# The last quarter of the next image's row transform, moved behind the last turn of the convolution

## The chip, the cores and the metric

The kernel runs on one core of a Trainium2 chip, in one launch. The metric is the device time of that core in microseconds, the median of a few executions. TensorE is called PE here, VectorE DVE, ScalarE ACT, GpSimd POOL and SyncE (the queue that issues the transfers) SP.

## What is computed

Sixteen images of 64 channels of 128x128, fp32, go through two layers. Each normalises its input over groups of channels and adds a convolution of the normalised image to it:

```python
def reference(x, conv_w, conv_b, bias, weight_re, weight_im):
    # layer 0: a 3x3 convolution (one column of weights for all three taps across)
    # plus the first 16x16 frequencies of an FFT of the image, mixed over channels and taken back
    v = _gn(x)
    conv_out = conv_general_dilated(v, w2d, padding=1) + conv_b
    x_fft = fftn(v, axes=(2, 3))[..., :16, :16]
    out_fft = einsum('bcxy,kcxy->bkxy', x_fft, k_fft)
    x = x + ifftn(out_fft, s=(H, W)).real + conv_out + bias
    # layer 1: tiles of 10x10 (8 kept), a 2-D transform of each, a product over channels
    # for every frequency, and the transform back
    v = _gn(x)
    tiles -> (Xre, Xim);  Y = X * (weight_re + i weight_im), summed over channels
    return x + inverse(Y)[..., 1:9, 1:9]
```

`_gn` is a group norm of 32 groups without gain: mean and variance of two channels over the whole image.

## The kernel before

One image is two 64x128 halves, one in each half of the 128 partitions (`xr[u]`). There are 8 trips of 2 images (`u` is 0 or 1), so 16 images, all written out; `more` is true for the 15 images that have another one behind them. Nothing is scheduled: every engine runs a list written by hand, and semaphores tie the lists together. PE's list is `image` (L1220), and it works on two images at once: on layer 0 and 1 of image u, and, in pieces put between, on the Fourier part of layer 0 of image u+1.

The stretch around the change, by engine:

- **PE, convolution** (`convolve`, L1041). Eight turns j = 0 to 7, each of two fills of a bank: taps (L1057, L1065) and waves, the Fourier part put back (L1072). Between turns stand the four quarters of the next image's row transform, `rows_ahead`: quarter q is `rows_dft` (one tiny product that opens the bank, L952, and 16 products, L956) and, from the second on, the transposes of the quarter before, `rows_dft_transposed` (four, L969). Before the change they stand behind the turns 0, 2, 4 and 6.
- **PE, behind the last turn.** The transposes of the last quarter (L969), six fillers (`keep_busy`, L943: products of the identity with itself whose result nobody reads), three of the sixteen products of the column transform (`columns_dft`, L978), then the small product of the statistics of layer 1 (`mean`, L937), then the other thirteen columns, then the tile transposes of layer 1 (`tiles`, L1123) and the transform of the tiles (L1144). One fp32 product of fillers and columns is two MATMUL records, one transpose is one.
- **DVE.** For each fill of the convolution it adds the bank to the image (L634) and takes statistics (L639); behind the last one it aggregates (L573) and writes what `mean` reads (L574). From `mean`'s result come variance (L581), scale and shift (L589 to L592), the first normalised rows (L645, L647), and `gather`, which lays out the tiles (L662) that PE's L1123 waits for.
- **ACT**, strictly in the order of its list: out of the bank of each quarter (L772), out of its transposes (L779), and only behind the last quarter's L779 the square root of layer 1 (L765, `root`), the normalised rows (L819, L821), the columns' result (L789), and then the tiles' copies (L836), which L1144 waits for.
- **POOL** normalises the rest of the rows in bands (L499, L507); the part of the buffer that held the next image's row transform is written only after the columns are done.

PE's waits at the places of interest: `rows_dft_transposed` waits for ACT's copy of that quarter (`a_done`), the columns for the last L779 (`b_done`), `mean` for DVE's L574, the tiles for `gather`. The row transform's image chunks come by SP's queue into buffers that the last quarter shares with the first.

Of the kernel before, what the change touches and what calls it, by code (L numbers as in the profile page):

```python
# [13 lines left out]
TRUNC = 16  # L14
# [10 lines left out]
CONV_FILLS = ROWPAIRS // 4  # L25
# [123 lines left out]
def conv_preact_kernel(nc, x, p_w, q_w, cw, conv_b, bias, c_ident, c_ident16, c_gmean, c_fwd,  # L149
# [11 lines left out]
    with ctx:  # L161
# [3 lines left out]
        def sem(name):  # L165
            return ctx.enter_context(nc.semaphore(name))
# [54 lines left out]
        ps = [ctx.enter_context(nc.psum_tensor(f"ps{b}", [P, 512], f32)) for b in range(4)]  # L221
        pw = [ctx.enter_context(nc.psum_tensor(f"pw{b}", [P, 2, 512], f32)) for b in range(2)]
        wide = [pw[b // 2][:, b % 2, :] for b in range(4)]
# [31 lines left out]
        conv_full, conv_done = sem("conv_full"), sem("conv_done")  # L255
# [19 lines left out]
        DVE_ROWS, ACT_ROWS = 3, 4  # L275
        TOP = DVE_ROWS + ACT_ROWS
        PADS = 31
        BUSY, BEFORE_MEAN = 6, 3
        LAST = TRIPS - 1
        COMBINED_AFTER, MIXED_AFTER = 3, 9  # L280
        Z_DMAS = 4
# [1 line left out]
        def upto(it, u, per_image, k=0):  # L283


            return it * (U * per_image) + (u * per_image + k)
# [39 lines left out]
        def box_order(it, u):  # L326

            return BOX_ORDER if it or u else FIRST_ORDER
# [110 lines left out]
        def steps_to(it, u, n):  # L439

            return 2 * (n + 1) + sum(m <= n for m in pad_chunks(it, u)) + max(0, n + 1 - DVE_BOXES)
# [491 lines left out]
        def _(pe):  # L933
            def mean(it, u, n):

                pe.wait_ge(stat_ready, upto(it, u, 2, n + 1))
                pe.matmul(ps[1][:, 0:3 * MEMBERS], gmean[:, 0:P], apiece[n][:, :, :].rearrange("p m s -> p (m s)"),  # L937
                          start=True, stop=True).then_inc(stat_mean, 1)

            def keep_busy(count, bank):  # L940

                for _ in range(count):
                    pe.matmul(bank[:, 0:P], ident[:, :], ident[:, :], start=True, stop=True)  # L943
# [18 lines left out]
            def rows_dft_transposed(it, u, quarters):  # L962

                for q in quarters:
                    pe.wait_ge(a_done, upto(it, u, 4, q + 1))
                    if q >= 2:
                        pe.wait_ge(b_done, upto(it, u, 4, q - 1))
                    for cc in range(4):
                        ins = pe.transpose(wide[2 + q % 2][:, P * cc:P * cc + P], a_t[:, q, P * cc:P * cc + P], ident[:, :])  # L969
                    ins.then_inc(b_full, 1)  # L970

            def columns_dft(it, u, part):

                if part[0] == 0:
                    pe.wait_ge(b_done, upto(it, u, 4, 4))
                for kx in part:
                    times = min(4, TRUNC - kx)
                    ins = pe.matmul(wide[0][:, 32 * kx:32 * kx + 32 * times].rearrange("p (t n) -> p t n", n=2 * TRUNC),  # L978
                                    b_t[:, 2 * kx:2 * kx + 2, :].rearrange("p k c -> p (k c)"),
                                    dft[:, :].unsqueeze(1).to_broadcast([P, times, 2 * TRUNC]), start=True, stop=True)  # L980
                if part[-1] == TRUNC - 1:
                    ins.then_inc(uu_full, 1)
# [55 lines left out]
            def convolve(it, u, more):  # L1038


                def banks(j):  # L1041
                    return [ps[2 * (j % 2) + par] for par in range(2)]

                def starts(j):
                    return [HALF // 2 * h + 4 * j for h in range(2)]

                def boxes_for(j):

                    needed = max(box_order(it, u).index(r // GCHUNK + more) for r in starts(j) for more in range(2))
                    pe.wait_ge(box_dve, upto(it, u, DVE_BOXES, min(needed + 1, DVE_BOXES)))  # L1050
                    pe.wait_ge(pool_step, upto(it, u, POOL, steps_to(it, u, needed)))

                def taps_own(j, par, first):

                    for h in range(2):
                        r = starts(j)[h] + par
                        pe.matmul(banks(j)[par][C * h:C * h + C, :], ws[:, C * par:C * par + C],  # L1057
                                  s[:, r:r + 4, :].rearrange("p r w -> p (r w)"), start=first, stop=False)

                def taps_other(j, first):  # L1060
                    for par in range(2):
                        lo = C * par
                        for h in range(2):
                            r = starts(j)[h] + 1 - par
                            pe.matmul(banks(j)[par][C * h:C * h + C, :], ws[lo:lo + C, 2 * C:3 * C],  # L1065
                                      s[lo:lo + C, r:r + 4, :].rearrange("p r w -> p (r w)"), start=par in first, stop=False)

                def waves_of(j, par):

                    for i in range(4):  # L1070
                        for h in range(2):
                            ins = pe.matmul(banks(j)[par][C * h:C * h + C, W * i:W * i + W],  # L1072
                                            ft[:, 2 * (starts(j)[h] + i) + par, :], cols[:, :],
                                            start=False, stop=(i == 3))
                    ins.then_inc(conv_full, 1)

                def taps_of(j):
                    boxes_for(j)
                    for par in range(2):
                        taps_own(j, par, True)  # L1080
                    taps_other(j, ())

                def rows_ahead(q):
                    rows_dft(it, u + 1, q)
                    if q:
                        rows_dft_transposed(it, u + 1, range(q - 1, q))

                coefficients(it, u, range(4, 6))
                if it or u:
                    pe.wait_ge(in_done, upto(it, u, IN_ALL) - 2)  # L1090
                pe.wait_ge(norm_ready, upto(it, u, 2, 1))
                after = {0: 0, 2: 1, 4: 2, 6: 3}
                taps_of(0)
                coefficients(it, u, range(6, 8))
                if it or u:
                    pe.wait_ge(in_done, upto(it, u, IN_ALL))
                taps_of(1)
                pe.wait_ge(ft_done, upto(it, u, 8, 8))
                for j in range(CONV_STEPS - 1):
                    if j >= 2:  # L1100
                        pe.wait_ge(conv_done, upto(it, u, CONV_FILLS, 2 * (j - 1)))
                        taps_of(j)
                    for par in range(2):
                        waves_of(j, par)
                    if more and j in after:
                        rows_ahead(after[j])
                j = CONV_STEPS - 1
                pe.wait_ge(conv_done, upto(it, u, CONV_FILLS, 2 * (j - 1)))
                boxes_for(j)
                taps_own(j, 0, True)  # L1110
                taps_other(j, (1,))
                waves_of(j, 0)
                taps_own(j, 1, False)
                waves_of(j, 1)
# [88 lines left out]
            def qt_written(it, u, grp):  # L1203
                pe.wait_ge(t2_low, upto(it, u, T2_ALL, (grp + 1) * T2_FILLS))
# [15 lines left out]
            def image(it, u, more):  # L1220
                convolve(it, u, more)
                if more:
                    rows_dft_transposed(it, u + 1, range(3, 4))
                keep_busy(BUSY if more else 2 * BUSY, wide[1])
                if more:
                    columns_dft(it, u + 1, range(0, BEFORE_MEAN))
                mean(it, u, 1)
                if more:
                    columns_dft(it, u + 1, range(BEFORE_MEAN, TRUNC))
                else:  # L1230
                    keep_busy(TRUNC - BEFORE_MEAN, wide[1])
                pe.wait_ge(weight_done, 4)
                pixels_and_spectra(it, u, 0, more)
                products(it, u, 0, more)
                pixels_and_spectra(it, u, 1, more)
                transpose(it, u, 0, more)
                products(it, u, 1, more, True)
                transpose(it, u, 1, more)
                qt_written(it, u, 1)
                for n in range(IN_FILLS):  # L1240
                    inverse(it, u, 1, n)
                    if more and n == 3:
                        coefficients(it, u + 1, range(0, 4))
# [13 lines left out]
            rows_inverse(0, 0)  # L1257
            coefficients(0, 0, range(0, 4))
            trips(pe, image)


# [46 lines left out]
```

## Time and profile before

| what | value |
|---|---|
| median of 3 runs | 2444.03 us (2442.85 to 2444.29) |
| the profiled execution | 2442.21 us; its span, first to last instruction, 2440.4 us |
| busy share: PE / DVE / ACT / POOL | 94% / 73% / 51% / 30% |
| mean granted clock of PE | 0.993 of full speed |

Times of single instructions come from the one profiled execution, counted from the start of its span. A row of the order in time gives start, length, engine, line, operation, what it writes and reads, how many records are merged in it, and in brackets the idle time of the engine before it with what ended it. Ends of matmuls are modelled: the next one starts before the end shown, so starts are compared with starts.

### The profile page before, as it was taken

How to read it: one execution, taken by the hardware profiler on the slowest of the kernel's cores; microseconds unless marked ns; L12 is line 12 of the kernel's file. 1: busy time of each engine (PE TensorE's matmuls, PEld its weight loads, DVE VectorE, ACT ScalarE, POOL GpSimd, SP SyncE). 2: the span in 40 equal slices, each digit the busy share in tenths (PEclk: the TensorE clock that was granted, in tenths of full speed). 3: DMA queues.
4: the chain of work that ended last, by engine and by line, in shares of the span. 5: the costliest groups of instructions: out<-in, count | busy, mean ns of one | idle time of the engine just before them, and what ended most of it. 6: DMA issues, size and time to landing. Idle time of an engine off the chain costs nothing.

```text
span 2440.4 us, 66482 instructions
## 1 busy us (share of the span) xinstructions
PE 2303.1 (94%) x28118; PEld 1854.8 (76%) x28118; DVE 1790.6 (73%) x3158; ACT 1255.8 (51%) x2162; POOL 742.3 (30%) x1021
## 2 busy tenths in 40 slices
PE   2699999999999999999999999999999999999997
PEld 1397795978869698695977869688695977869696
DVE  3387776877868687786877768688686877768765
ACT  1256464654636456354554636456364564646454
POOL 4615133151421415123151420515123151330510
PEclk9799999999999999999999999999999999999999
DMA  9705527063370714528154270724518054270402
GB/s 234 225 15 156 125 71 209 15 189 79 103 178 28 215 39 142 139 58 213 25 165 103 85 196 16 212 54 131 151 51 217 19 167 109 73 207 15 129 1 70
DMA packets 245771, 282.46 MB, mean 116 GB/s; under 512 B 27492, under 2 KB 224612, under 8 KB 241124
## 3 DMA queue, kind: packets, MB, share of 16 engines
q1 hardware_dynamic: 243200, 277.03, 42.2%
q8 instruction: 224, 3.67, 0.6%
q10 hardware_dynamic: 2276, 1.18, 0.2%
q14 instruction: 71, 0.58, 0.1%
HBM read 208.92 MB, written 67.11 MB: 113 GB/s over the span
## 4 chain that ended last, share of the span: by engine, by line
PE 80%; DVE 14%; ACT 3%; DMA 2%; issue 1%; ACTq 0%; DVEq 0%
PE pw L1144 17%; PE pw L1166 15%; PE ps L1057 9%; PE ps L1123 8%; PE ps L1215 7%; DVE u L695 7%; PE ps L1065 5%; DVE s_x L681 4%; PE ps L1191 4%; PE ps L1072 3%; PE pw L956 3%; PE pw L1034 2%; PE pw L969 1%; PE pw L994 1%; ACT u L882 1%
## 5 line engine op out<-in xcount | busy, mean ns | idle before, releaser
L474 POOL TENSOR_TENSOR pairs<-s_x 128x504 f32<-128x504 f32 (+1 forms) x272 | 297.8, 1095 | 900.5 <-DMA s_x<-in_x_dram 713.6
L1144 PE MATMUL pw<-fwd,xp 100*128 100x100 f32 x4096 | 530.4, 274 | 17.8 <-issue 8.8
L681 DVE COPY s_x<-pw 64x400 f32<-64x400 f32 x768 | 440.1, 573 | 114.2 <-PE pw L1144 104.9
L1144 PEld LDWEIGHTS pw<-fwd,xp 100*128 100x128 f32 x4096 | 496.2, 192 | 28.2 <-issue 11.4
L836 ACT COPY xp<-ps 100x512 f32<-100x512 f32 x512 | 296.8, 586 | 250.4 <-PE ps L1123 249.6
L1166 PE MATMUL pw<-wf,s_x 128*128 128x128 f32 x3200 | 396.2, 279 | 1.6
L1166 PEld LDWEIGHTS pw<-wf,s_x 128*128 128x128 f32 x3200 | 371.1, 192 | 4.2 <-issue 4.1
L695 DVE TENSOR_TENSOR u<-ps,u 100x512 f16<-100x512 f32 x512 | 311.9, 682 | 55.6 <-ACT u L882 55.6
L634 DVE TENSOR_TENSOR xr<-ps,xr 128x512 f32<-128x512 f32 x256 | 165.9, 685 | 250.6 <-PE ps L1072 250.6
L871 ACT COPY u<-pw 128x512 f32<-128x512 f32 (+1 forms) x416 | 234.0, 570 | 209.4 <-PE pw L1166 209.0
L1123 PE MATMUL ps<-ident,s_x 128*100 128x128 f32 x2048 | 303.7, 272 | 10.2 <-DVE s_x L662 8.4
L1191 PE MATMUL ps<-ident,u 128*100 128x128 f32 x2048 | 280.4, 279 | 18.3 <-DVE u L695 8.0
L882 ACT CAST u<-ps 100x512 f16<-100x512 f32 x512 | 281.6, 591 | 29.8 <-PE ps L1191 27.0
L1191 PEld LDWEIGHTS ps<-ident,u 128*100 128x100 f32 x2048 | 210.7, 128 | 84.5 <-DVE u L695 72.6
L1057 PE MATMUL ps<-s_x,ws 128*64 128x512 f32 x1024 | 248.8, 597 | 0.8 <-DVE xr L634 0.7
L1123 PEld LDWEIGHTS ps<-ident,s_x 128*100 128x100 f32 x2048 | 232.9, 134 | 13.7 <-issue 13.7
L1215 PE MATMUL ps<-inv,u 100*128 100x64 f16 x6144 | 206.7, 193 | 13.8 <-DVE u L695 11.9
L1215 PEld LDWEIGHTS ps<-inv,u 100*128 100x128 f16 x6144 | 199.3, 98 | 23.5 <-DVE u L695 18.1
L772 ACT COPY u<-pw 128x512 f32<-128x512 f32 x64 | 37.5, 586 | 329.5 <-PE pw L956 329.5
L705 DVE TENSOR_TENSOR xr<-ps,xr 128x512 f32<-128x512 f32 x256 | 171.0, 687 | 38.7 <-PE ps L1215 36.5
L662 DVE COPY s_x<-u 128x800 f32<-128x800 f32 x256 | 161.1, 635 | 46.4 <-POOL u L507 38.9
L567 DVE BATCH_NORM_STATS2 st<-xr 128x6 f32<-128x512 f32 x256 | 153.3, 677 | 23.1 <-DMA ident<-in_c_ident_dram 23.1
(90 smaller groups left out, 2389.1 us busy)
## 6 DMA issues: line engine op xcount, KB each, us to landing
xr<-in_x_dram SPq DMA_DIRECT2D x64, 1024.0 KB, 15.7
out_dram<-xr SPq DMA_DIRECT2D x256, 256.0 KB, 3.5
s_x<-in_x_dram SPq DMA_DIRECT2D x496, 128.0 KB, 2.9
xp<-in_x_dram SPq DMA_DIRECT2D x128, 256.0 KB, 3.6
u<-in_x_dram SPq DMA_DIRECT2D x128, 256.0 KB, 3.6
wf<-in_p_w_dram SPq DMA_DIRECT2D x1, 3200.0 KB, 11.1
xr<-in_q_w_dram SPq DMA_DIRECT2D x1, 3200.0 KB, 18.6
xp<-xp SPq DMA_DIRECT2D x60, 32.0 KB
```

What stands on the lines that cost most here:

```text
L474: pool.tensor_tensor(two[:, :, 1:W - 1], dst[:, :, 0:W - 2], dst[:, :, 2:W], ALU.add).then_inc(pool_step, 1)
L681: ins = dve.tensor_copy(dst, src[:, v])
L695: dve.tensor_tensor(low, ps[(n + 2) % 4][0:PX, :].rearrange("p (o h t) -> p t h o", o=4, h=2), high, ALU.subtract).then_inc(t2_low, 1)
L836: act.copy(px[k % 2][0:PX, :], ps[2 + k % 2][0:PX, :]).then_inc(t1_done, 1)
L871: act.copy(dst, src).then_inc(fq_done, 1)
L882: act.copy(qt[0][0:PX, :, :, 4 * n:4 * n + 4], ps[(n + 2) % 4][0:PX, :].rearrange("p (o h t) -> p t h o", o=4, h=2)).then_inc(t2_high, 1)
L1057: pe.matmul(banks(j)[par][C * h:C * h + C, :], ws[:, C * par:C * par + C], s[:, r:r + 4, :].rearrange("p r w -> p (r w)"), start=first, st ...
L1123: ins = pe.transpose(ps[2 + k % 2][0:PX, P * j:P * j + P], tile, ident[:, :])
L1144: ins = pe.matmul(pw[(m // 2) % 2][:, m % 2, PX * j:PX * j + PX], px[m % 2][0:PX, P * j:P * j + P], fwd[0:PX, :], start=True, stop=True)
L1166: ins = pe.matmul(wide[n % 4][:, P * j:P * j + P], spec[:, 4 * n + j, :], wf[:, 4 * n + j, :], start=True, stop=True)
L1191: ins = pe.transpose(ps[(n + 2) % 4][0:PX, P * j:P * j + P], yt[:, 4 * n + j, :], ident[:, :])
L1215: ins = pe.matmul(ps[n % banks][:, KEPT * j:KEPT * j + KEPT], qt[v][0:PX, t, :, :].rearrange("p h o -> p (h o)"), inv[0:PX, KEPT * w:KEPT ...
```

## The change

- Quarter 3 of the next image's row transform and the transposes of quarter 2 leave their place behind turn 6 and stand behind turn 7.
- Behind them come a wait (that DVE has added turn 6's fills) and two fillers into the bank that turn 6 used, `ps[0]`; then the last quarter's transposes as before.
- `mean` moves ahead of the six fillers, and all sixteen columns stand behind them; before, three columns stood ahead of `mean`.
- In the last image (no next one) `mean` stands, as before, behind twelve fillers; behind it there are six fillers instead of thirteen.

```diff
-        BUSY, BEFORE_MEAN = 6, 3
+        BUSY = 6
...
-                after = {0: 0, 2: 1, 4: 2, 6: 3}
+                after = {0: 0, 2: 1, 4: 2}
...
             def image(it, u, more):
                 convolve(it, u, more)
                 if more:
+                    rows_dft(it, u + 1, 3)
+                    rows_dft_transposed(it, u + 1, range(2, 3))
+                    pe.wait_ge(conv_done, upto(it, u, CONV_FILLS, CONV_FILLS - 2))
+                    keep_busy(2, ps[0])
                     rows_dft_transposed(it, u + 1, range(3, 4))
-                keep_busy(BUSY if more else 2 * BUSY, wide[1])
+                else:
+                    keep_busy(2 * BUSY, wide[1])
+                mean(it, u, 1)
+                keep_busy(BUSY, wide[1])
                 if more:
-                    columns_dft(it, u + 1, range(0, BEFORE_MEAN))
-                mean(it, u, 1)
-                if more:
-                    columns_dft(it, u + 1, range(BEFORE_MEAN, TRUNC))
-                else:
-                    keep_busy(TRUNC - BEFORE_MEAN, wide[1])
+                    columns_dft(it, u + 1, range(TRUNC))
                 pe.wait_ge(weight_done, 4)
```

The lists of DVE, ACT, POOL and SP stay as they are; only PE's changes, in two places of each of 15 images. A row below is a line of the kernel, its operation, what it writes and reads, the shape, and how many stand in a row.

PE before, from behind turn 6's waves to the end of turn 7:

```order
L952 MATMUL pw<-dft 32x1
L956 MATMUL pw<-xp,dft 32x256 x16
L969 MATMUL pw<-ident,u 128x128 x4
L1057 MATMUL ps<-s_x,ws 64x512 x2
L1065 MATMUL ps<-s_x,ws 64x512 x4
L1072 MATMUL ps<-cols,u 64x128 x8
L1057 MATMUL ps<-s_x,ws 64x512 x2
L1072 MATMUL ps<-cols,u 64x128 x8
```

PE after the change, the same instructions:

```order
L1057 MATMUL ps<-s_x,ws 64x512 x2
L1065 MATMUL ps<-s_x,ws 64x512 x4
L1072 MATMUL ps<-cols,u 64x128 x8
L1057 MATMUL ps<-s_x,ws 64x512 x2
L1072 MATMUL ps<-cols,u 64x128 x8
L952 MATMUL pw<-dft 32x1
L956 MATMUL pw<-xp,dft 32x256 x16
L969 MATMUL pw<-ident,u 128x128 x4
```

The quarter (L952, L956) and the four transposes (L969) moved from ahead of the last turn to behind it.

PE before, from the last quarter's transposes (L969) to the first tiles (L1123):

```order
L969 MATMUL pw<-ident,u 128x128 x4
L943 MATMUL pw<-ident 128x128 x6
L978 MATMUL pw<-dft,u 128x128 x3
L937 MATMUL ps<-apiece,gmean 128x12
L978 MATMUL pw<-dft,u 128x128 x10
L978 MATMUL pw<-dft,u 128x96
L978 MATMUL pw<-dft,u 128x64
L978 MATMUL pw<-dft,u 128x32
L1123 MATMUL ps<-ident,s_x 100x128 x8
```

PE after the change, from the two new fillers to the first tiles:

```order
L943 MATMUL ps<-ident 128x128 x2
L969 MATMUL pw<-ident,u 128x128 x4
L937 MATMUL ps<-apiece,gmean 128x12
L943 MATMUL pw<-ident 128x128 x6
L978 MATMUL pw<-dft,u 128x128 x13
L978 MATMUL pw<-dft,u 128x96
L978 MATMUL pw<-dft,u 128x64
L978 MATMUL pw<-dft,u 128x32
L1123 MATMUL ps<-ident,s_x 100x128 x8
```

The two fillers are new, the product of the statistics (L937) stands directly behind the transposes, and fillers and all columns stand behind it.

## Rows read from the trace of the kernel before

**Rows 1.** The page's busy times: engine, us, share, instructions.

```profile
PE 2303.1 (94%) x28118; PEld 1854.8 (76%) x28118; DVE 1790.6 (73%) x3158; ACT 1255.8 (51%) x2162; POOL 742.3 (30%) x1021
```

**Rows 2.** PE's waits: who, for whom, us in total, times, longest us.

```profile
PE ps L1123 <- DVE s_x L662: 8.4, 17, 0.5
...
PE pw L1144 <- DVE s_x L681: 5.2, 15, 0.3
```

**Rows 3.** PE in order of time, one of the 15 images, turn 6 to tiles.

```profile
999.91 0.64 PE L1072 MATMUL ps<-cols,u 128*64 128x128 f16 x16
1000.48 0.22 PE L952 MATMUL pw<-dft 128*32 128x1 f32 x2
1000.63 1.09 PE L956 MATMUL pw<-xp,dft 64*32 64x256 f32 x32
...
1002.24 1.08 PE L1057 MATMUL ps<-s_x,ws 128*64 128x512 f32 x4
...
1005.70 0.66 PE L969 MATMUL pw<-ident,u 128*128 128x128 f32 x4
1006.20 1.50 PE L943 MATMUL pw<-ident 128*128 128x128 f32 x12
1007.53 0.91 PE L978 MATMUL pw<-dft,u 128*128 128x128 f32 x6
1008.41 0.39 PE L937 MATMUL ps<-apiece,gmean 128*128 128x12 f32 x2
1008.65 3.07 PE L978 MATMUL pw<-dft,u 128*128 128x128 f32 x26
1012.23 1.05 PE L1123 MATMUL ps<-ident,s_x 128*100 128x128 f32 x8 [0.51 <-DVE s_x L662]
```

**Rows 4.** DVE in order of time, the same image: first add of turn 7, statistics.

```profile
1004.73 0.69 DVE L634 TENSOR_TENSOR xr<-ps,xr 128x512 f32<-128x512 f32 x1 [1.75 <-PE ps L1072]
...
1008.18 0.17 DVE L574 TENSOR_TENSOR apiece<-gmean,triple 128x12 f32<-128x12 f32 x1
```

**Rows 5.** ACT in order of time, the same image.

```profile
1001.91 0.59 ACT L772 COPY u<-pw 128x512 f32<-128x512 f32 x1 [6.97 <-PE pw L956]
1002.39 1.06 ACT L779 COPY u<-pw 128x512 f32<-128x512 f32 x1
...
1009.09 0.30 ACT L765 ACTIVATE sm<-sm,eps 128x1 f32<-128x1 f32 x1 [1.63 <-DVE sm L581]
...
1011.76 0.59 ACT L789 COPY xp<-pw 128x512 f32<-128x512 f32 x1
1012.88 1.07 ACT L836 COPY xp<-ps 100x512 f32<-100x512 f32 x2 [0.53 <-PE ps L1123]
```

**Rows 6.** PE in order of time, the last image, which has no rows ahead.

```profile
2319.04 0.64 PE L1072 MATMUL ps<-cols,u 128*64 128x128 f16 x16
2319.51 1.03 PE L1057 MATMUL ps<-s_x,ws 128*64 128x512 f32 x4
...
2325.70 0.38 PE L937 MATMUL ps<-apiece,gmean 128*128 128x12 f32 x2
...
2329.51 1.05 PE L1123 MATMUL ps<-ident,s_x 128*100 128x128 f32 x8 [0.42 <-DVE s_x L662]
```

**Rows 7.** The start, in stretches: PE, PEld, DVE, ACT, POOL busy, granted clock, DMA.

```profile
82.00:86.00 4.00, 2.82 (x54) 2.82 (x56) 1.12 (x2) 1.86 (x3) 3.92 (x2) 0.50 1.00 330
...
90.00:94.00 4.00, 4.00 (x52) 1.72 (x50) 0.00 (x0) 1.93 (x2) 3.92 (x2) 1.00 0.00 0
```

**Rows 8.** DVE in order of time, layer 1's second half of that image.

```profile
1049.92 2.33 DVE L681 COPY s_x<-pw 64x400 f32<-64x400 f32 x4 [3.11 <-PE pw L1144]
```

**Rows 9.** PE in order of time, the first tiles of three earlier images.

```profile
129.51 1.05 PE L1123 MATMUL ps<-ident,s_x 128*100 128x128 f32 x8 [0.51 <-DVE s_x L662]
...
717.58 0.83 PE L1123 MATMUL ps<-ident,s_x 128*100 128x128 f32 x6 [0.51 <-DVE s_x L662]
...
865.45 0.94 PE L1123 MATMUL ps<-ident,s_x 128*100 128x128 f32 x7 [0.51 <-DVE s_x L662]
```

## The prediction

> **What bounds the kernel now.** I read the busy times first: PE is busy 94% of the span, DVE 73%, ACT 51% [rows 1]. Then PE's waits: behind the start there is hardly any idle time left on PE, and the largest item that comes back with every image is the wait of the tile transposes (L1123) for DVE's gather, 8.4 us in 17 waits of 0.5 us at most; the one of L1144 for DVE's L681, 5.2 us in 15, stands in another part of the image [rows 2]. So the kernel is a list of PE work, and a change gains what PE work it takes away or what PE idle time it fills. Then PE in order of time around that wait [rows 3]: the reader is to see that between the end of turn 7 and the tiles PE does 1.33 us of fillers (1006.20 to 1007.53) and then still idles 0.51 us, while just ahead of turn 7 it does 1.76 us of real work that nobody needs yet (1000.48 to 1002.24). DVE's row shows the other side: it idles 1.75 us ahead of turn 7's first add [rows 4], and everything from there to the tiles hangs on that add. ACT in order of time [rows 5] shows the copies that will lie close together after the change. The last image [rows 6] is a probe: it has no rows ahead, so it shows how turn 7 and its statistics run when turn 7 follows turn 6 directly.
>
> **The change, part by part.** All for the image of rows 3, times on its scale.
>
> *Turn 7 comes earlier.* The quarter and the four transposes leave, 1.76 us (1000.48 to 1002.24) [rows 3]. In the last image a turn follows the waves ahead of it by 0.47 us (2319.04 to 2319.51) [rows 6], here the quarter follows them by 0.57 (999.91 to 1000.48), so turn 7 starts at 999.91 + 0.47 = 1000.38, 1.86 us earlier.
>
> *The statistics come earlier.* Does DVE keep up? In the last image, from turn 7's start to `mean` it is 6.19 us (2319.51 to 2325.70) [rows 6]; in the others 6.17 (1002.24 to 1008.41) [rows 3]. So DVE's part is as long without its idle time: its 1.75 us of idle [rows 4] are just used up. `mean` can start at 1000.38 + 6.19 = 1006.57. Before, it started 0.06 behind the end of L574 (1008.18 + 0.17 = 1008.35) [rows 4]: it was DVE's time too, hidden under the modelled end of a column.
>
> *PE's way to `mean`.* Turn 7 takes 3.46 (1002.24 to 1005.70) and ends at 1003.84. The moved rows take 1.76: 1005.60. The added wait is for DVE's adds of turn 6; DVE was done with all of turn 6 by 1004.73 - 1.75 = 1002.98 [rows 4], so it costs nothing, and would cost only if DVE lagged by 2.6 us more. Two fillers are four records at 1.33 / 12 = 0.111: 0.45, so 1006.05. The last transposes take 0.50 (1005.70 to 1006.20): 1006.55. That meets DVE's 1006.57.
>
> *The cover of the transposes' wait.* They need ACT's copy of quarter 3. The quarter ends 1.24 behind its start (1000.63 + 1.09 - 1000.48), so at 1005.08; L772 starts 0.19 later (1001.72 to 1001.91) and takes 0.59 [rows 5]: 1005.86. PE asks at 1006.05, 0.19 to spare. That cover is what the two fillers and the moved transposes make; without it each further 0.1 us would be paid on PE in full, since `mean` stands behind the transposes.
>
> *From `mean` to the tiles on PE.* `mean` takes 0.24 (1008.41 to 1008.65), the six fillers 1.33: 1008.14. Thirteen columns took 3.07 to the end of the last one; three more are six records, 0.67: 3.74, end at 1011.88. A following group starts 0.16 ahead of the end shown (1005.70 + 0.66 against 1006.20), so the tiles can start at 1011.72 [rows 3].
>
> *From `mean` to the tiles over DVE and ACT.* The root stands on ACT behind both L779. The first starts 0.48 behind L772 (1001.91 to 1002.39), at 1005.75, and ends 1.06 later at 1006.81; the second takes the transposes that end at 1006.05 + 0.66 = 1006.71 and ends at 1006.81 + 1.06 = 1007.87. Undisturbed the root would start 0.68 behind `mean` (1008.41 to 1009.09), at 1007.25: it slips by 0.62. From root to tiles it is 3.14 (1009.09 to 1012.23): 1011.01 [rows 3, 5]. PE arrives at 1011.72, so the gather is no longer waited for, with 0.71 to spare. The columns' wait for the second L779 is covered too, by the six fillers (1007.87 against 1008.14, 0.27 to spare).
>
> *What is late next.* ACT's copy of the columns (L789) starts at the columns' end plus 0.04 (1011.72 to 1011.76), at 1011.92, and lets the tile copy L836 start 0.48 later at 1012.40, where PE's tiles alone would allow 1011.72 + 0.65 = 1012.37. L836 started at 1012.88 [rows 5]: 0.48 earlier. A new seam between fillers, transposes and columns costs a little that the merged rows don't show; from nothing to 0.06 by the first columns (0.88 for six records from 1007.53 to `mean`, less 0.67, of which most is the wait for L574). I take 0.45 us for each of the 15 images: 6.75 us.
>
> *The last image.* `mean` stays where it was, and the tiles wait for the gather as before (2329.51). Seven fillers less are 14 x 0.111 = 1.55 us of more idle time ahead of the tiles, 1.97 with the 0.42 there. That costs nothing unless the clock falls. After the long idle time at the start the granted clock was 0.50 from 82 to 86 us and 1.00 from 90 [rows 7], that is 1.2 and 2.4 GHz, so a fall could cost at most half of some 8 us once, 4 us; I take 0. The Trainium skill ("TensorE: Matmul & The Clock Gate", Part 1) says that the reduced clock is the default and that activity releases it, which speaks against taking fillers away; by it the sum would be worse by up to those 4 us, if a gap of 2 us were enough, and no row of this case shows such a gap.
>
> *Everything behind the tiles* hangs on PE: DVE restarts in layer 1's second half from a PE event after 3.11 us of idle [rows 8], and SP's transfers wait for PE's reads. The chunks of quarter 3 are used later than now; POOL's wait for the columns comes behind a band that it must finish first.
>
> **Sum.** Against the profiled execution: 2442.21 - 6.75 = 2435.5. The median of the runs lies 1.8 higher (2444.03), so I predict 2444.03 - 6.75 = 2437.3 us, 0.28% faster.
>
> **The rivals.**
> 1. *The transposes wait for ACT.* If L772 lands 0.25 us later than its cover allows, `mean` and all behind it slip by that, and 15 x 0.20 = 3 us are left: 2441.0. For it: only 0.19 us of cover, by modelled ends. Against it: ACT has been idle 6.97 us when that copy comes [rows 5].
> 2. *Given back later.* If the wait of L1144 for L681 [rows 2] or another one grows by what PE gains, nothing is left: 2444.0. For it: the wait is there in 15 images. Against it: rows 8.
> 3. *Slower: the supply of instructions.* The images are not equally long, though they do the same: from tiles to tiles it is 146.78 us (865.45 to 1012.23) and 147.87 (717.58 to 865.45), 1.09 more; from the first image's tiles to these (129.51 to 1012.23) it is 882.72 in six images, 2.04 more than six times 146.78, so about 5.1 in fifteen [rows 3, 9]. No rows tell which engine makes it; stretches of PE that run short of instructions would look so, and four more records with their weight loads per image shift where they fall. If every one of the 15 images paid 1.09, that is 16.4 - 5.1 = 11.3 us more, and 2437.3 + 11.3 = 2448.6. It decides the sign from 0.45 us of added excess per image. Against it: four records are little beside some 1750 per image (28118 / 16 [rows 1]). The same lottery can end the other way: without any excess 2432.2.
> 4. *The clock falls in the last image:* up to 2441.3.
>
> That the change doesn't do what it says is excluded by the order of the instructions.
>
> **How the numbers follow.** Chances: forecast 0.60 (its own range 2435.5 to 2439.1 and a little beyond), rival 1 0.14, rival 2 0.12, rival 3 slower 0.08 and its good end 0.04, rival 4 0.02. The range 2434.0 to 2442.5 leaves out the slower end (0.08), most of rival 2 (0.09) and most of the good end (0.03): 0.20. A measurement of this kernel tells some 0.2% from no change, 4.9 us, so faster means below 2439.1. Of the forecast 0.56 lie there, with the good end 0.60; within 0.2% are its other 0.04, rivals 1, 2 and 4: 0.32; slower 0.08.
>
> **What would show it.** In the changed profile: L1123's wait for L662 gone in 15 images, kept (near 2 us) in the last; turn 7 directly behind turn 6 and no DVE idle time ahead of its first add; `mean` 6.2 us behind turn 7's start, and about 5.15 us from `mean` to the tiles; L765 directly behind an L779 on ACT. An L969 that waits for ACT's L772 would be rival 1; an unchanged span beside a vanished L1123 wait, with L681 waits grown, rival 2; a wider spread of the time from tiles to tiles, rival 3; a granted clock below 1 behind 2327 us, rival 4. I am wrong outright if DVE's statistics turn out slower with ACT copying beside them, since they alone set when `mean` starts.

## The result, and the profile after

| | before | changed |
|---|---|---|
| median, 19 runs of each | 2443.71 us | 2439.22 us |
| ratio, 95% interval | | 0.9985 [0.9978, 0.9992] |
| span of the profiled execution | 2440.4 us | 2437.3 us |

The changed kernel is 0.15% faster by the ratio (3.7 us), 4.5 us by the medians. 6.75 us was forecast. The time lies inside the predicted range, and between no change and what was forecast.

The page's busy times of the changed kernel (engine, us, share, instructions), against [rows 1]:

```profile
PE 2303.4 (95%) x28164; PEld 1858.1 (76%) x28164; DVE 1785.9 (73%) x3158; ACT 1249.4 (51%) x2162; POOL 742.6 (30%) x1021
```

PE's waits in the changed kernel, against [rows 2]:

```profile
PE pw L1144 <- DVE s_x L681: 5.2, 15, 0.3
...
PE pw L1034 <- issue: 3.7, 8, 1.2
...
PE ps L1123 <- DVE s_x L662: 2.4, 2, 2.0
```

The tiles' wait is gone in 15 images; of its 2.4 us, 2.0 is the last image. L1144's wait is what it was. A new one stands at L1034, in the final inverse (layer 1's transform back, L1215, with fp16 transposes for the next image, L1034, between its groups). "issue" is idle time in which PE waited for nothing that the profile shows, no engine and no transfer of data. The kernel before has fewer and shorter waits of this kind in the final inverse, at L1215 (those at L1144, 8.8 us in 16, are the same in both kernels):

```profile
PE ps L1215 <- issue: 1.9, 4, 0.8
```

PE in order of time in the changed kernel, turn 6 to tiles of the same image, against [rows 3]:

```profile
1000.26 0.64 PE L1072 MATMUL ps<-cols,u 128*64 128x128 f16 x16
1000.73 1.03 PE L1057 MATMUL ps<-s_x,ws 128*64 128x512 f32 x4
...
1004.13 0.22 PE L952 MATMUL pw<-dft 128*32 128x1 f32 x2
...
1006.25 0.61 PE L969 MATMUL pw<-ident,u 128*128 128x128 f32 x4
1006.90 0.39 PE L937 MATMUL ps<-apiece,gmean 128*128 128x12 f32 x2
1007.15 1.58 PE L943 MATMUL pw<-ident 128*128 128x128 f32 x12
1008.57 3.66 PE L978 MATMUL pw<-dft,u 128*128 128x128 f32 x32
1012.06 1.06 PE L1123 MATMUL ps<-ident,s_x 128*100 128x128 f32 x8
```

DVE and then ACT in the same stretch, against [rows 4, 5]:

```profile
1003.24 0.68 DVE L634 TENSOR_TENSOR xr<-ps,xr 128x512 f32<-128x512 f32 x1
...
1006.68 0.17 DVE L574 TENSOR_TENSOR apiece<-gmean,triple 128x12 f32<-128x12 f32 x1
```

```profile
1005.56 0.59 ACT L772 COPY u<-pw 128x512 f32<-128x512 f32 x1 [10.28 <-PE pw L956]
1006.05 1.94 ACT L779 COPY u<-pw 128x512 f32<-128x512 f32 x2
1007.77 0.29 ACT L765 ACTIVATE sm<-sm,eps 128x1 f32<-128x1 f32 x1
...
1012.26 0.59 ACT L789 COPY xp<-pw 128x512 f32<-128x512 f32 x1 [1.76 <-PE pw L978]
1012.75 1.08 ACT L836 COPY xp<-ps 100x512 f32<-100x512 f32 x2
```

Turn 7 follows turn 6 at 0.47 us, DVE has no idle time ahead of its first add, the statistics' product comes 6.17 us behind turn 7's start and 0.05 behind the end of L574, the tiles 5.16 us behind it and without a wait, and on ACT the root follows the second L779 without idle time.

PE in order of time in the changed kernel: the tiles of the first image, of the twelfth and thirteenth, of the fifteenth and the last, and the last group of the program:

```profile
129.25 1.06 PE L1123 MATMUL ps<-ident,s_x 128*100 128x128 f32 x8
...
1744.96 1.06 PE L1123 MATMUL ps<-ident,s_x 128*100 128x128 f32 x8
1891.27 1.06 PE L1123 MATMUL ps<-ident,s_x 128*100 128x128 f32 x8
...
2184.10 1.06 PE L1123 MATMUL ps<-ident,s_x 128*100 128x128 f32 x8
2324.87 1.05 PE L1123 MATMUL ps<-ident,s_x 128*100 128x128 f32 x8 [1.99 <-DVE s_x L662]
...
2418.82 7.32 PE L1215 MATMUL ps<-inv,u 100*128 100x64 f16 x192 [1.75 <-DVE u L695]
```

The kernel before, the fifteenth image's tiles and the last group:

```profile
2188.76 1.05 PE L1123 MATMUL ps<-ident,s_x 128*100 128x128 f32 x8 [0.51 <-DVE s_x L662]
...
2423.45 5.77 PE L1215 MATMUL ps<-inv,u 100*128 100x64 f16 x192 [1.75 <-DVE u L695]
```

These rows take the difference of the spans apart:

| stretch | before | changed | difference |
|---|---|---|---|
| start to the first tiles | 129.51 | 129.25 | -0.26 |
| the shortest image, tiles to tiles ("clean") | 146.78 | 146.31 (1744.96 to 1891.27) | -0.47 |
| 14 images, first to fifteenth tiles | 2059.25 | 2054.85 | -4.40 |
| of these, excess over 14 clean images | 4.3 | 6.5 | +2.2 |
| fifteenth to last tiles | 140.75 | 140.77 | +0.02 |
| last tiles to the end | 110.89 | 112.43 | +1.54 |

So an undisturbed image gained 0.47 us, as forecast (0.45), and two things took more than half of 15 x 0.47 = 7.05 us back: images that run longer than the clean one, and the end of the last image.

The first is nearly all at one line. Set against the clean image row by row, the changed kernel loses 6.0 of its 6.5 us of excess at L1034; the waits of that view are 3.7 us of it, since the view counts from the modelled end of the product ahead and leaves out short gaps.

The second is the granted clock. In stretches of the changed kernel (PE, PEld, DVE, ACT, POOL busy, clock, DMA):

```profile
2420.00:2422.00 2.00, 2.00 (x48) 2.00 (x45) 1.38 (x3) 0.00 (x0) 0.00 (x0) 0.56 0.00 0
2422.00:2424.00 2.00, 2.00 (x48) 2.00 (x46) 1.12 (x2) 0.00 (x0) 0.00 (x0) 0.59 0.04 8
```

The level is the lower one, 1.2 GHz, for most of these 4 us, and the last group takes 7.32 us instead of 5.77.

### The profile page after: what moved, and what is told of

It is laid out like the page before. It is cut to its first block, busy times and chain, and to the rows that moved or that the text cites. A ratio compares the mean times of both kernels' runs of the same rounds, so it can differ in the third digit from the quotient of the medians.

```text
span 2437.3 us, 66574 instructions
## 1 busy us (share of the span) xinstructions
PE 2303.4 (95%) x28164; PEld 1858.1 (76%) x28164; DVE 1785.9 (73%) x3158; ACT 1249.4 (51%) x2162; POOL 742.6 (30%) x1021
## 3 DMA queue, kind: packets, MB, share of 16 engines
q8 instruction: 224, 3.67, 0.6%
## 4 chain that ended last, share of the span: by engine, by line
PE 78%; DVE 15%; ACT 3%; DMA 2%; issue 1%; ACTq 0%; DVEq 0%
PE pw L1144 17%; PE pw L1166 15%; PE ps L1057 8%; PE ps L1215 8%; DVE u L695 7%; PE ps L1123 7%; PE ps L1065 5%; DVE s_x L681 4%; PE ps L1191 4%; PE pw L1034 3%; PE ps L1072 3%; PE pw L978 2%; PE pw L956 2%; DVE st L639 1%; DVE xr L634 1%
## 5 line engine op out<-in xcount | busy, mean ns | idle before, releaser
L1144 PE MATMUL pw<-fwd,xp 100*128 100x100 f32 x4096 | 530.4, 274 | 18.3 <-issue 8.8
L681 DVE COPY s_x<-pw 64x400 f32<-64x400 f32 x768 | 440.2, 573 | 135.1 <-PE pw L1144 125.8
L1144 PEld LDWEIGHTS pw<-fwd,xp 100*128 100x128 f32 x4096 | 496.2, 192 | 28.6 <-issue 11.4
L1123 PE MATMUL ps<-ident,s_x 128*100 128x128 f32 x2048 | 303.8, 272 | 4.2 <-DVE s_x L662 2.4
L1123 PEld LDWEIGHTS ps<-ident,s_x 128*100 128x100 f32 x2048 | 234.2, 134 | 6.4 <-issue 6.4
L772 ACT COPY u<-pw 128x512 f32<-128x512 f32 x64 | 37.5, 586 | 379.3 <-PE pw L956 379.3
L1215 PE MATMUL ps<-inv,u 100*128 100x64 f16 x6144 | 207.4, 193 | 11.9 <-DVE u L695 11.9
L1215 PEld LDWEIGHTS ps<-inv,u 100*128 100x128 f16 x6144 | 200.5, 98 | 21.1 <-DVE u L695 18.1
```

Of the source, the lines that this page charges most:

```text
L681: ins = dve.tensor_copy(dst, src[:, v])
L1123: ins = pe.transpose(ps[2 + k % 2][0:PX, P * j:P * j + P], tile, ident[:, :])
L1144: ins = pe.matmul(pw[(m // 2) % 2][:, m % 2, PX * j:PX * j + PX], px[m % 2][0:PX, P * j:P * j + P], fwd[0:PX, :], start=True, stop=True)
L1215: ins = pe.matmul(ps[n % banks][:, KEPT * j:KEPT * j + KEPT], qt[v][0:PX, t, :, :].rearrange("p h o -> p (h o)"), inv[0:PX, KEPT * w:KEPT ...
```

## The experiments

Theory: the gain of an undisturbed image is as worked out; PE's instructions come late in the final inverse, and where they do hangs on where the list is cut for the transfers that bring it; the last image's missing fillers cost clock. Rival: the stalls belong to the new order itself. Every ratio stands against the kernel before on the same chip; the runs were made on several chips, so medians of different runs compare less well than ratios. "Excess" is, as above, the time from the first to the fifteenth tiles less 14 clean images, in the profiled execution. The expectations count from each trace's very shortest image, which makes it up to 0.3 us more.

**The changed kernel again**, no edit.

> The changed kernel once more, unaltered. Theory (clean gain and lottery): an image without stalls is 0.47 us shorter than before (146.78 to 146.31 us from tiles to tiles), 7.0 us in 15 images; of that some is lost to stretches in which PE runs short of instructions in the final inverse (L1215, L1034), which sum to about 6.5 us over the 14 periods in the changed kernel's trace against 4.3 before, and to a lower granted clock in the last 3 us (the last L1215 group took 7.32 us instead of 5.77). In another execution the clean period is again 146.31, but the stalls stand in other images with another sum (2 to 9 us), and the last L1215 group may take 5.8. Rival (the stalls belong to the new order): the same images, sizes and sum (6.5 +- 0.5), and 7.3 us for the last group.

2439.71 us, ratio 0.9989 [0.9981, 0.9998]. Clean image 146.3 again. Excess 8.5 us (129.03 to 2185.86) instead of 6.5, and the images with more than 1 us of it are other ones (1, 5, 6, 7 and 8 instead of 2 and 4 of the fourteen). The last group took 7.32 us again, and the clock fell a second time, directly behind the last image's idle time of 1.99 us:

```profile
2326.00:2330.00 4.00, 2.94 (x16) 2.69 (x17) 1.49 (x4) 1.80 (x4) 2.43 (x5) 0.70 0.00 0
```

So the stalls are no fixed part of the new order, and from execution to execution they move the time by microseconds.

The traces also hold the transfers that bring PE its list: the page counts 224 packets, 3.67 MB, on queue 8 ("instruction"). The longest wait at L1034 in the changed kernel is 1.20 us and ends at 379.44. Of the transfers that start between 376.96 and 376.98 us (packets, MB, time as a share of 16 engines in these 0.02 us):

```profile
q8 instruction: 1, 0.02, 274.7%
```

That packet took 0.88 us, landed at 377.85, and PE went on 1.59 us behind it. Each of the 49 "issue" waits at L1034 and L1215 in all the traces of this document ends 1.28 to 1.59 us behind the landing of such a packet. And if PE's list is counted through (one place for each product, each weight load and each of PE's semaphore instructions), all 49 stand at the same place of a block of 256, to within one. So PE waits there for the next block of its list. An image of the changed kernel is 3589 places long and one of the kernel before 3581, against 14 x 256 = 3584: the two new fillers add eight places to every image, and so the list is cut elsewhere in each.

**The six fillers away** behind the statistics' product, in the 15 images.

```diff
                 mean(it, u, 1)
-                keep_busy(BUSY, wide[1])
+                if not more:
+                    keep_busy(BUSY, wide[1])
```

> The changed kernel without the six fillers behind the product of the statistics in the 15 images. Theory: PE's list from that product to the tiles (5.15 us) is what starts the tiles now, with the gather ready 1 us earlier. Without the fillers the columns start when ACT's second L779 ends, about 8.0 on the scale of the image at 1000 us instead of 8.57, so 0.54 us less per image, 8 us in all: ratio about 0.995 against before, clean period 145.8, and a PE wait of about 0.6 us ahead of the columns. Rival (the gather or ACT's copies set the start of the tiles): the period stays at 146.3.

2428.42 us, ratio 0.9941 [0.9927, 0.9954]; clean image 145.84, excess 3.8. PE in order of time, columns and tiles of one image:

```profile
1000.83 3.76 PE L978 MATMUL pw<-dft,u 128*128 128x128 f32 x32 [0.72 <-ACT u L779]
1004.42 1.06 PE L1123 MATMUL ps<-ident,s_x 128*100 128x128 f32 x8
```

As expected to about 0.1 us: in the changed kernel PE's own list sets the start of the tiles, and the fillers in it cover a wait of 0.72 us with 1.4 us of nothing. The kernel before without its six fillers was not run; there the product of the statistics started 0.06 us behind L574 [rows 4], so DVE set its start and not the fillers ahead of it. That taking them away alone would have brought nothing there is argued from that row, not shown.

**The quarter alone**: moved with its fillers, but the old order behind it.

```diff
-                after = {0: 0, 2: 1, 4: 2, 6: 3}
+                after = {0: 0, 2: 1, 4: 2}
...
                 if more:
+                    rows_dft(it, u + 1, 3)
+                    rows_dft_transposed(it, u + 1, range(2, 3))
+                    pe.wait_ge(conv_done, upto(it, u, CONV_FILLS, CONV_FILLS - 2))
+                    keep_busy(2, ps[0])
                     rows_dft_transposed(it, u + 1, range(3, 4))
```

> One part of the change: quarter and transposes behind the last turn with the two fillers, but the six fillers and three columns stay ahead of the product of the statistics as before. Theory: that product then waits on PE behind 1.3 us of fillers and 0.9 us of columns that the statistics no longer hide; tiles 3.8 us behind it: about 146.8 +- 0.1 us per clean image, as before, no gain. Rival (moving the quarter is what pays): 146.3 or less.

2444.82 us, ratio 1.0005 [0.9996, 1.0014]; clean image 146.73, excess 5.8. DVE and then PE in order of time, statistics, fillers, statistics' product and tiles:

```profile
1006.66 0.17 DVE L574 TENSOR_TENSOR apiece<-gmean,triple 128x12 f32<-128x12 f32 x1
```

```profile
1006.68 1.50 PE L943 MATMUL pw<-ident 128*128 128x128 f32 x12
...
1008.82 0.29 PE L937 MATMUL ps<-apiece,gmean 128*128 128x12 f32 x2
...
1012.53 1.05 PE L1123 MATMUL ps<-ident,s_x 128*100 128x128 f32 x8 [0.51 <-DVE s_x L662]
```

No gain: counted from turn 6 (at 1000.24 here, at 999.91 in [rows 3]) the statistics are ready 1.9 us earlier, and their product stands in PE's list behind the fillers and columns that used to cover its wait.

**The order alone**: the product ahead, the quarter where it was.

```diff
-                after = {0: 0, 2: 1, 4: 2}
+                after = {0: 0, 2: 1, 4: 2, 6: 3}
...
-                    rows_dft(it, u + 1, 3)
-                    rows_dft_transposed(it, u + 1, range(2, 3))
-                    pe.wait_ge(conv_done, upto(it, u, CONV_FILLS, CONV_FILLS - 2))
-                    keep_busy(2, ps[0])
                     rows_dft_transposed(it, u + 1, range(3, 4))
```

> The other part: the product of the statistics ahead of the six fillers and all columns behind it, but the quarter stays behind turn 6. Theory: the product waits about 2.1 us for the statistics (idle on PE), and 1.33 us of fillers and all columns come behind it: tiles about 1.2 us later than before, clean period 148.0, 18 us in all, ratio about 1.0075. Rival (the new order alone pays, since the root starts no later): 146.8 or less.

2487.2 us, ratio 1.0184 [1.017, 1.0199]: slower, but by 44 us and not by 18. The wait is as expected; the clock falls behind it. PE in order of time, and a stretch in the columns of that view:

```profile
1026.31 0.39 PE L937 MATMUL ps<-apiece,gmean 128*128 128x12 f32 x2 [2.05 <-DVE apiece L574]
1026.56 2.88 PE L943 MATMUL pw<-ident 128*128 128x128 f32 x12
```

```profile
1026.00:1030.00 4.00, 3.69 (x18) 3.69 (x19) 2.97 (x12) 1.60 (x3) 0.55 (x1) 0.58 0.98 205
```

After 2.05 us of idle time the twelve records took 2.88 us, 1.50 at the full clock. The one of the 14 images in which it did not fall took 148.16 us, as expected; the others 149.8 to 150.6. This run keeps the changed kernel's last image, which costs about 2.8 of the 44 us (113.7 us from the last tiles to the end against 110.9).

**Small stores, changed kernel** and **small stores, kernel before**: one row of eight is stored, and the other seven rows of the result are left unwritten.

```diff
-                    sp.dma_start(out_v[it, u, :, HALF * h + lr:HALF * h + lr + STORE_ROWS, :],
-                                 xr[u][C * h:C * h + C, lr:lr + STORE_ROWS, :]).then_inc(x_out[u][k % IN_FLIGHT], 16)
+                    sp.dma_start(out_v[it, u, :, HALF * h + lr:HALF * h + lr + 1, :],
+                                 xr[u][C * h:C * h + C, lr:lr + 1, :]).then_inc(x_out[u][k % IN_FLIGHT], 16)
```

> The changed kernel with each store of the result cut from eight rows to one (an eighth of its bytes; the other rows of the result are left unwritten), same number of transfers and waits. Theory (PE's instructions come late where the stores and the loads fill the transfer engines, in the final inverse): the excess over the clean period in the first 14 periods falls from 6.6 and 8.8 us in the two traces to under 2 us, the clean period stays 146.3. Rival (the excess is PE's own, whatever else moves): it stays at 5 us or more.

> The kernel before with the same cut of the stores (the other rows of the result are left unwritten). Theory: the excess falls from 4.3 us to under 2, the clean period stays 146.8, and the changed kernel with small stores is 7 us (15 x 0.47) shorter than this one, less what the last image's clock costs it (about 1.5 us). Rival (the change itself makes stalls): less than 4.5 us between the two.

The excess is 0.2 us (128.92 to 2177.48) and 0.7 us (129.32 to 2184.96); the clean images stay at 146.3 and 146.8; the "issue" waits at L1034 and L1215 are gone from both. The same stretch of one image's final inverse, first in the changed kernel, then in it with small stores; the column before the last is the load of the transfer engines:

```profile
374.00:382.00 8.00, 6.80 (x227) 6.49 (x224) 5.71 (x10) 4.88 (x7) 7.42 (x9) 1.00 0.77 211
```

```profile
373.00:381.00 8.00, 8.00 (x274) 7.81 (x272) 7.11 (x12) 4.87 (x8) 7.44 (x9) 1.00 0.11 26
```

The same packets of the list can be compared in these two traces. Those behind which PE waited eight times in the changed kernel start 1.25 to 2.39 us earlier in their image with small stores. The one shown above starts 100.45 us behind its image's tiles, with small stores 98.06 us; it takes 0.88 and 0.93 us. So that packet is not slower under the stores' load, it starts later.

With small stores the change brings 7.1 us over the 14 images (2055.64 to 2048.56), 6.6 by clean images and 0.5 by the excess. The medians, 2435.79 and 2431.38, differ by only 4.4, which by itself is on the side of the rival (less than 4.5). The traces put the difference into the last image: from the last tiles to the end the changed kernel takes 113.7 us and the other 108.8. The last group ran at the lower level in both (7.32 and 7.28 us); in the changed one the clock had also fallen directly behind the last image's idle time, and from 2319.7 to 2329.9 us it was 0.50. That made the way from the tiles to the last group 4.9 us longer (98.86 instead of 93.95).

**Thirteen fillers in the last image** again, the rest as changed.

```diff
-                keep_busy(BUSY, wide[1])
+                keep_busy(BUSY if more else 13, wide[1])
```

> The changed kernel with the thirteen fillers of before in the last image, behind its product of the statistics. Theory (two us of idle time ahead of the last image's tiles let the granted clock fall there in some executions): no fall between the tiles and the final inverse of the last image, and from the last image's tiles to the end 110.9 to 112.4 us instead of 112.4 to 113.7: about 1 us less in the median. Rival (the fall in the final inverse has another cause, the wait of 1.75 us ahead of it): the last L1215 group takes 7.3 us here too in some executions; then at most 0.6 us less.

2437.69 us, ratio 0.9977 [0.9968, 0.9986]; excess 5.0. From the last tiles to the end it is 110.9 us, the last group took 5.77, and no fall is in the trace. The intervals overlap with those of the changed kernel (0.9985 and 0.9989), so the 2 us in the medians are not clear of noise by themselves.

**128 places later**: 32 fillers (64 products and 64 weight loads) in the long wait at the start.

```diff
             mix(0, 0)
+            keep_busy(32, wide[1])
             rows_inverse(0, 0)
```

> The changed kernel with 32 more fillers in PE's first long wait, ahead of the first image's inverse rows, where PE idles for 19.7 us: 64 records with their weight loads, so that all instructions behind them lie 128 places later in PE's list; nothing else. Theory (where PE's list is cut for fetching decides where it runs short): the clean period stays at 146.3, and the excess stands in other images than in the two traces so far (0, 1, 3 above 1 us in one; 0, 4, 5, 6, 7 in the other). Rival (it hangs on the transfers alone): the same range of 6 to 9 us and no shift that the two traces do not show between themselves. The start may gain or lose a few us by the clock.

2433.05 us, ratio 0.9957 [0.9942, 0.9972]; clean image 146.3, excess 0.3 us (130.03 to 2178.65). The same place of the same image, first in the changed kernel, then shifted:

```profile
376.46 1.78 PE L1034 MATMUL pw<-ident,u 128*64 128x128 f16 x55
379.44 0.44 PE L1034 MATMUL pw<-ident,u 128*64 128x128 f16 x9 [1.20 <-issue]
```

```profile
376.54 2.00 PE L1034 MATMUL pw<-ident,u 128*64 128x128 f16 x64
```

The 64 records run through. The stalls did not move to other images, as was expected, they went; nothing in the 15 images was changed for that but the place in the list.

**256 places later** (64 fillers) and **the kernel before, 128 places later** (32 fillers), the same line.

> The changed kernel with 64 fillers in PE's first long wait instead of 32: 128 records with their weight loads, so everything behind them lies 256 places later in PE's list than in the changed kernel. The page lists PE's instructions among 224 packets of about 16.4 KB for 3.67 MB, and 66574 instructions. Theory (where the list is cut into packets decides where PE runs short; a packet is a fixed number of places): if a packet is 256 places, the cuts lie as in the unshifted kernel and the excess over the clean period is back at 5 to 9 us in 14 periods, against 0.6 with 128 places. Rival (the fillers help in another way, by the later start or the clock): the excess stays under 2 us.

> The kernel before with the same 32 fillers (128 places). Theory: the excess is a matter of place and not of the change, so it differs from the 4.3 us of the unshifted kernel before (0.5 to 7 us), with a clean period of 146.8; against the shifted changed kernel (2433.1 us, excess 0.6) it is longer by 15 x 0.47 = 7.0 plus its own excess less 0.6, less 1 to 1.5 us that the last image costs the other: 2439 to 2446. Rival (the shift takes the stalls from any kernel): excess under 1 us and 2439 us.

With 256 places the excess is back, 6.0 us (128.78 to 2183.16), and the time too: 2439.55 us, ratio 0.9981 [0.9972, 0.999]. So the effect repeats with 256 places, and it is neither the fillers nor the start. The kernel before, shifted by 128, has an excess of 1.3 us and takes 2439.49 us, 0.998 [0.9971, 0.9989]. Between the two kernels at 128 places the medians differ by 6.4 us, but they come from two chips; by the ratios (0.9980 and 0.9957) it is 5.6 us, by the profiled spans 5.1. Of these, the 14 images give 7.6 (6.6 by clean images, 1.0 by the excess); the changed kernel gives back 1.6 behind the last tiles, by the clock, and 0.9 at the start and in the fifteenth image.

**A version that beats both**: the six fillers away, thirteen in the last image; and the same 128 places later.

```diff
                 mean(it, u, 1)
-                keep_busy(BUSY, wide[1])
+                if not more:
+                    keep_busy(13, wide[1])
```

> The changed kernel without the six fillers behind the product of the statistics in 15 images and with thirteen of them in the last one. Theory: clean period 145.84 as in the run without the six fillers, and from the last image's tiles to the end 110.9 us instead of 112.4: 2427 us or 1.4 less than that run's 2428.4, with the excess of the code's place (3.8 us there) unchanged, since nothing ahead of the last image moved. Rival (the last image's clock does not hang on these fillers): 2428.4.

> The same with the 32 fillers at the start (128 places). Theory: clean period 145.84; 1 us more at the start, and the excess another one than 3.8 us, from 0.5 to 8: 2425 to 2432. If the excess is under 1 us it is the shortest of all, about 2424 to 2425.

2427.51 us, ratio 0.9931 [0.9919, 0.9944], and 2429.18 us, 0.9933 [0.9921, 0.9946]. The last tiles and last group of the first one:

```profile
2314.25 1.05 PE L1123 MATMUL ps<-ident,s_x 128*100 128x128 f32 x8 [0.42 <-DVE s_x L662]
...
2408.20 5.77 PE L1215 MATMUL ps<-inv,u 100*128 100x64 f16 x192 [1.75 <-DVE u L695]
```

No fall, as expected. The shift bought nothing here (excess 3.9 and 4.2): with 24 places less per image than the changed kernel (3565) the cuts lie elsewhere. 0.7% is what the move is worth once the six fillers behind the product are taken away as well and the last image has its thirteen again.

## Why the prediction was right or wrong

- *The bound and the place of the gain*: right. The wait of L1123 went in 15 images, a clean image is 0.47 us shorter (0.45 taken).
- *Turn 7 earlier, DVE just keeping up, its added wait for turn 6 free*: right; 6.17 us from turn 7 to the product (6.19).
- *From the product to the tiles on PE*: 5.16 us (5.15). *Over DVE and ACT*: the root came 0.87 us behind the product, not 1.30; the two L779 take 1.94 together, and the first starts 0.49 behind L772. The spare time was larger than worked out, with no effect on the sum.
- *Two parts that need each other*: the prediction costed them together. The runs show that the quarter alone brings nothing, and the order alone costs 44 us.
- *The sum, "Everything behind the tiles hangs on PE"*: this step failed. It multiplied a clean image by 15, and that held for every wait on another engine. It left PE's own supply of instructions at what it was before, 4.3 us over 14 images; in the changed kernel it was 6.5 and 8.5 us in two traces. This is rival 3, with the right mechanism. The runs add the place (L1034, in the final inverse) and the price, 2.2 and 4.2 us instead of the 11.3 us set there.
- *The last image, "I take 0"*: failed too. It cost 1.54 us in the profiled execution, 2.8 us in the second trace, where the clock fell twice, and 4.9 us with small stores, by one long fall behind the tiles, which is more than the 4 us taken as the most. Rival 4 got 0.02 where it should have been a term of the sum. For the fall directly behind the tiles the prediction named the idle time of some 2 us: with 1.99 us of it (six fillers) the clock fell there in 3 of 7 traces, with 0.42 us (thirteen) in none of 7, and behind 2.05 us in 13 of 15 images of the order alone. That points to the idle time and does not tell why it fell in some executions only. The fall in the last group was not foreseen. The Trainium skill ("TensorE: Matmul & The Clock Gate", Part 1) says that activity releases the reduced clock. The last image agrees in part: with more idle time it got the lower level (0.70 over 2326 to 2330 us in the second trace), but not in every execution.
- *The chances*: by the ratio the time lies within 0.2%, the band that had 0.32; the likelier one, faster by more, was missed by 1.2 us in the ratio. That the time lies in the stated range is in part luck: the room above the forecast was left mainly for rivals 1 and 2, and neither came: L969 waits for ACT once, 0.2 us, as before, and L1144's wait for L681 did not grow.

What stays open: the last group ran at the lower clock in all seven traces of kernels with six fillers in the last image, and in one of seven with thirteen (the kernel before with small stores). The idle time directly ahead of it is 1.75 us in all of them. Why fillers some 95 us earlier should decide it, or whether this is chance, no run here shows.

## What to carry to other kernels

Moving work into another engine's wait pays only if what ends that wait moves ahead in the same list; then ask what the old fillers still cover, since here they cost another 0.47 us per image (146.31 to 145.84), as much as the move had brought. Where PE is busy 95% of the time with a list written out in full, a gain of 0.2% is no larger than what the place of the instructions does (6 us here, by a shift of 128 places): measure before and after once more with the list shifted before believing or doubting it. And a filler that hides a wait of 2 us may be holding the clock: price it by a row at the lower level (1.5 us for one group here), not at nothing.

## What the runs showed that was not expected

PE can run short of instructions in the middle of a run of the same product, where short fp16 products stand close together and the stores of the result load the transfer engines: waits of up to 1.20 us in rows of the changed kernel, 5.0 to 8.5 us over 14 images at one place of the list, 0.3 at 128 places later, 6.0 again at 256, and 0.2 with an eighth of the stores' bytes. The Trainium skill ("Runtime: NRT & Kernel Launch", Instruction fetch mechanics) says that the list is refilled in blocks of 16 KiB, 256 instructions, over a DMA queue, and that crossing a boundary is mostly hidden. The blocks agree with the repeat at 256 places, with the 49 waits at one place of 256, and with 224 packets for 3.67 MB. Mostly hidden agrees too for most of the 224 packets of the changed kernel's trace, but not for the eight behind which PE waited in the final inverse, under the stores' load. Why the cuts at 128 places cost almost nothing in the changed kernel, no run here shows.

The clock fell behind 2.05 us of idle time on PE in the run of the order alone, in 13 of its 15 images; in the one shown the granted clock over the next 4 us was 0.58.
